# A perceiver layer on one core: first weighing chunk by query tile, and the stage behind the cross attention staggered by batch

## The diff under test

At the turn from scores to weighing, the last score chunk, its maximum, the exponent, the transposes, the parts and the product of weighing chunk 0 go by query tile (`tiles`), and their order on the engines is interleaved. The transposes of the attention result, the `wo` product, the layer norm, the transposes of h and the `wv` product go by batch or tile in one interleaved order. The result of batch 0 is transposed inside batch 1's weighing. The four weights of that stage are loaded by SyncE into other memory and some earlier; GpSimd makes low parts in four pieces of 128x512 and VectorE makes that of `awv`. The ternary work of units 8 to 11 begins one chunk earlier, and its unit 7 moves behind the first weighing chunk.

```diff
             def tp_of(u, q): ...       # chunk 0: tile q is transposed into bank q
+        ACCT = [pair(4), pair(0)]
+        HTT = [pair(6), pair(4)]
+        OUTB = (4, 5, 2, 3)
...
@@ SyncE
             for i in range(2, 32):
                 load_item(i)
+                if i == 26:
+                    sp.wait_ge(scores, 2 * (2 + B * CPB))
+                    sp.dma_start(wo_raw.rearrange("p c e -> p (c e)"), xwo).then_inc(wo_loaded, 16)
+                if i == 29:
+                    sp.wait_ge(pT_full, parts(1, 3))
+                    sp.dma_start(awk_raw.rearrange("p c e -> p (c e)"), awk).then_inc(awk_loaded, 16)
+            sp.wait_ge(val_lo, 2 * (2 * CPB - 1))
+            sp.dma_start(stage[:, 0, :, :].rearrange("p r d -> p (r d)"), awq).then_inc(awq_loaded, 16)
+            sp.wait_ge(val_lo, 2 * 2 * CPB)
+            sp.dma_start(stage[:, 1, :, :].rearrange("p r d -> p (r d)"), awv).then_inc(awv_loaded, 16)
...
@@ GpSimd
-            weight_low(3, 0, qT)
-            weight_low(4, 1, w0)
+            pool.wait_ge(wo_hi, 1)
+            for c in range(DC):
+                nc.gpsimd.tensor_tensor(wo[1][:, c, :], wo_raw[:, c, :], raw(wo[0][:, c, :]), ALU.subtract).then_inc(wo_lo, 1)
+            pool.wait_ge(awq_hi, 1)
+            ...                          # four pieces of awq
             inverse_root(pool, 1)
-            weight_low(5, 2, w1)
-            weight_low(6, 3, knT)
+            ...                          # four pieces of awk
@@ TensorE
-                transpose_probs(b, 0)
-                for u in range(PU):
+                transpose_probs(b, 0, (0,))
+                transpose_probs(b, 0, (1,))
+                weigh(b, 0, (0,))
+                transpose_probs(b, 1)
+                weigh(b, 0, (1,))
+                for u in range(1, PU):
                     if u + 1 < PU:
                         transpose_probs(b, u + 1)
                     weigh(b, u)
-                    if u == (7, 3)[b]:
+                    if u == (7, 2)[b]:
                         totals(1 + b)
-            transpose_round(pe, 4, a_norm, 0)
-            pe.wait_ge(w_lo, 4)
-            round_banks(pe, 5, range(4), fresh=4)
-            transpose_round(pe, 6, h_ready, T4)
-            pe.wait_ge(w_lo, 5)
-            round_banks(pe, 7, range(4), fresh=6)
-            pe.wait_ge(w_lo, 6)
-            round_banks(pe, 8, range(4))
-            pe.wait_ge(w_lo, 7)
+                    if b and u == 5:
+                        acc_transposes(0)
+            pe.wait_ge(wo_lo, DC)
+            wo_product(0)
+            acc_transposes(1)
+            wo_product(1)
+            wo_product(2)
+            h_transposes(0)
+            wo_product(3)
+            pe.wait_ge(awv_lo, 1)
+            pe.wait_ge(ht_lo, 1)
+            round_banks(pe, N1, (0,))
+            h_transposes(1)
+            round_banks(pe, N1, (1,))
+            pe.wait_ge(ht_lo, 2)
+            round_banks(pe, N1, (2, 3))
+            pe.wait_ge(awq_lo, DC)
+            round_banks(pe, N1 + 1, range(4))
+            pe.wait_ge(awk_lo, DC)
@@ ScalarE
-                exponent(b, 0)
+                exponent(b, 0, (0,))
+                probs_high(b, 0, (0,))
+                exponent(b, 0, (1,))
+                probs_high(b, 0, (1,))
                 exponent(b, 1)
-                values_high(b, 1)
-                probs_high(b, 0)
+                values_high(b, 1, (0,))
...
@@ VectorE
-                elif g in (24, 26):
-                    magnitudes(10 + (g - 24) // 2)
-                elif 28 <= g < 32:
+                elif g in (24, 25):
+                    magnitudes(g - 14)
+                elif 27 <= g < 31:
...
-                maxima(b)
-                values_low(b, 0)
-                weights_step(16 * b + CPB - 1)
-                probs_low(b, 0)
-                values_low(b, 1)
+                raw_scores(last, (0,))
+                maximum(b, 0)
+                values_low(b, 0, (0,))
+                raw_scores(last, (1,))
+                maximum(b, 1)
+                probs_low(b, 0, (0,))
+                values_low(b, 0, (1,))
+                probs_low(b, 0, (1,))
+                values_low(b, 1, (0,))
                 for u in range(PU):
...
+                    if u == 0:
+                        values_low(b, 1, (1,))
+                        weights_step(16 * b + CPB - 1)
...
-            round_dve(dve, 4)
-            layer_norm(dve, 1, 5)
+            tile_stats(dve, 1, 0)
+            acc_low(1)
+            tile_norm(dve, 1, 0)
+            ...                          # stats and norm of tiles 1 to 3, with h_low(0) before the norm of tile 2
```

More of the change, by code:

```diff
@@ L30 @@
 PU = CPB + 1
+PN = PU + 1
 def perceiver_layer(nc, x, ctx, ctxT, consts, small, xwq, xwk, xwv, xwo, awq, awk, awv, awo,
@@ L76, in perceiver_layer @@
         w1 = slot(W1_SLOT)
-        kT = slot(HT_SLOT)
+        wo = slot(Q_SLOT)
+        kT = [[vn[v][:, 2 * b:2 * b + 2, :].rearrange("p a (h n) -> p (a h) n", n=L) for v in range(2)] for b in range(B)]
         kv = [w1, w0]
@@ L136, in perceiver_layer, with tp_of, tp_block, pair @@
         PV = ps[:, 6:8, :]
-        TOT = ps[:, 4, 0:UNITS]
+        def tp_of(u, q):
+            if u == 0:
+                return ps[:, q, :].rearrange("p (k n) -> p k n", n=P)
+            return TPb[u % 2][:, :, q * P:(q + 1) * P]
+        def tp_block(u, tiles):
+            return TPb[u % 2] if len(tiles) == QT else tp_of(u, tiles[0])
+        TOT = ps[:, 4, 0:UNITS]
+        def pair(n):
+            return ps[:, n:n + 2, :].rearrange("p a (h n) -> p (a h) n", n=L)
+        ACCT = [pair(4), pair(0)]
+        HTT = [pair(6), pair(4)]
+        OUTB = (4, 5, 2, 3)
         spare = wt8[:, UNITS - 2:UNITS, :].rearrange("p a n -> p (a n)").bitcast(bf16)
@@ L147, in perceiver_layer @@
         out_stored = sem("out_stored")
+        wo_loaded = sem("wo_loaded")
+        awq_loaded = sem("awq_loaded")
+        awv_loaded = sem("awv_loaded")
+        awk_loaded = sem("awk_loaded")
+        wo_hi = sem("wo_hi")
+        wo_lo = sem("wo_lo")
+        awq_hi = sem("awq_hi")
+        awq_lo = sem("awq_lo")
+        awv_hi = sem("awv_hi")
+        awv_lo = sem("awv_lo")
+        awk_hi = sem("awk_hi")
+        awk_lo = sem("awk_lo")
+        acc_full = sem("acc_full")
+        kt_hi = sem("kt_hi")
+        kt_lo = sem("kt_lo")
+        o_full = sem("o_full")
+        ht_full = sem("ht_full")
+        ht_hi = sem("ht_hi")
+        ht_lo = sem("ht_lo")
         pool_init = sem("pool_init")
@@ L250, in perceiver_layer @@
                   (PX, None, w0, None)]
-        HALF = [half[n] for n in (0, 1, 0, 1, 1, 0, 1, 0, 1, 0, 0)]
-        N1, N2 = 4, 10
+        HALF = [half[n] for n in (0, 1, 0, 1, 0, 1, 0, 0)]
+        N1, N2 = 4, 7
         Q1T, K1T = w0, w1
@@ L264, in splits_before @@
             return sum(4 for r in ROUNDS[:n] if r[0] not in (PX, PR))
-        def xupds_before(n):
-            return sum(4 for r in ROUNDS[:n] if r[0] == PX)
         def banks_free(pe, n, m):
[L270 to L282, removed]
+            if n in (2, 3):
+                pe.wait_ge(lo_done, splits_before(n - 2) + m + 1)
+            elif n == N2 - 1:
+                pe.wait_ge(v1_done, m + 1)
         def split(pe, n):
@@ L331, in tile_stats @@
             else:
-                dve.wait_ge(full, fulls_before(n) + t + 1)
-                nc.vector.tensor_tensor(x_sb[:, t, :], x_sb[:, t, :], HALF[n][:, t, :], ALU.add).then_inc(x_upd, 1)
+                if which == 1:
+                    dve.wait_ge(o_full, t + 1)
+                else:
+                    dve.wait_ge(full, fulls_before(n) + t + 1)
+                bank = OUTB[t] if which == 1 else t
+                nc.vector.tensor_tensor(x_sb[:, t, :], x_sb[:, t, :], ps[:, bank, :], ALU.add).then_inc(x_upd, 1)
                 dve.wait_ge(x_upd, T4 * (which - 1) + t + 1)
@@ L446, in _ @@
             weight_low(2, 2, w0)
-            weight_low(3, 0, qT)
-            weight_low(4, 1, w0)
+            pool.wait_ge(wo_hi, 1)
+            for c in range(DC):
+                nc.gpsimd.tensor_tensor(wo[1][:, c, :], wo_raw[:, c, :], raw(wo[0][:, c, :]), ALU.subtract).then_inc(wo_lo, 1)
+            pool.wait_ge(awq_hi, 1)
+            for c in range(DC):
+                nc.gpsimd.tensor_tensor(w1[1][:, c, :], KSRC[0][:, c, :], raw(w1[0][:, c, :]), ALU.subtract).then_inc(awq_lo, 1)
             inverse_root(pool, 1)
-            weight_low(5, 2, w1)
-            weight_low(6, 3, knT)
+            pool.wait_ge(awk_hi, 1)
+            for c in range(DC):
+                nc.gpsimd.tensor_tensor(knT[1][:, c, :], awk_raw[:, c, :], raw(knT[0][:, c, :]), ALU.subtract).then_inc(awk_lo, 1)
             inverse_root(pool, 2)
@@ L487, in score, with transpose_probs, weigh @@
                     last.then_inc(scores, 1)
-            def transpose_probs(b, u):
-                pe.wait_ge(probs_ready, PU * b + u + 1)
+            def transpose_probs(b, u, tiles=range(QT)):
```

(119 more changed lines are left out.)

44 lines of the change are left out of this document (29 added, 15 removed).

## The computation

```python
x = x + xattn(layernorm(x))
#   q, k_new, v_new = h @ wq.T, h @ wk.T, h @ wv.T
#   k, v = concat(ctx, k_new), concat(ctx, v_new)
#   softmax(q @ k.T / sqrt(512)) @ v @ wo.T
x = x + attn(layernorm(x))
#   linear attention, 16 heads of 32, chunks of 64: q, k, v = h @ wq.T, h @ wk.T, h @ wv.T
#   q = (q @ fq1.T + b) * (q @ fq2.T + b), k likewise; causal (q k.T) v; rms norm; @ wo.T
x = x + ffn(layernorm(x))
#   ternary weights, 8-bit activations, silu(gate) * up, Walsh-Hadamard transform, down
```

## Baseline

| what | before |
|---|---|
| time, median of 3 (us) | 490.13 |
| the profiled execution: its own time / span in the trace (us) | 492.32 / 490.5 |
| TensorE matmul busy (us) | 425.5 |
| VectorE busy (us) | 341.7 |
| ScalarE busy (us) | 218.9 |
| GpSimd busy (us) | 84.1 |
| share of TensorE in the chain that ended last | 63% |
| granted TensorE clock, 270 to 300 us (share of full) | 0.79 |

### Its profile

How to read it: one execution, slowest core, us unless ns; L and a number is a source line. 1 busy time by engine, 2 the same in 40 slices (tenths; PEclk the granted TensorE clock), 3 DMA queues, 4 the chain that set the end, 5 groups by cost and what they waited for, 6 DMA issues and landing times.

```text
span 490.5 us, 5782 instructions
## 1 busy us (share of the span) xinstructions
PE 425.5 (87%) x2278; PEld 333.1 (68%) x2278; DVE 341.7 (70%) x471; ACT 218.9 (45%) x332; POOL 84.1 (17%) x57
## 2 busy tenths in 40 slices
PE   5599999959999999959999673999985967889786
PEld 4488988838888888748888562887762733546573
DVE  4224466958987699695799278023898689999962
ACT  1433465464765334466663701133554234356152
POOL 2720000000000000000001736000000015944800
PEclk8699999998999999979999795999995879999979
DMA  8914055554944466654444202000000000000001
GB/s 317 420 77 152 21 171 192 210 198 173 319 195 171 172 257 257 258 193 151 171 172 171 86 1 86 0 1 0 2 2 0 1 0 0 1 2 23 21 3 43
DMA packets 9099, 57.52 MB, mean 117 GB/s; under 512 B 1008, under 2 KB 1264, under 8 KB 2416
## 3 DMA queue, kind: packets, MB, share of 16 engines
q1 hardware_dynamic: 7200, 43.52, 24.1%
q10 hardware_dynamic: 1872, 13.63, 7.4%
HBM read 56.10 MB, written 1.05 MB: 117 GB/s over the span
## 4 chain that ended last, share of the span: by engine, by line
PE 63%; DVE 22%; ACT 6%; issue 4%; POOL 3%; DMA 2%; SPq 0%; ACTq 0%; DVEq 0%
PE ps L484 19%; PE ps L295 17%; PE ps L507 15%; DVE wst L393 3%; POOL arena L442 3%; DVE wst L1153 2%; DVE wst L392 2%; PE ps L679 2%; DVE wt L1060 2%; DMA wst<-in_xattn_wq 2%; PE ps L494 2%; PE ps L660 2%; PE ps L639 2%; DVE arena L1005 1%; DVE pT L1028 1%
## 5 line engine op out<-in xcount | busy, mean ns | idle before, releaser
L507 PE MATMUL ps<-arena,pT 128*128 128x512 f32 x408 | 100.3, 403 | 5.3 <-DVE pT L1028 5.3
L748 ACT CAST arena<-stage 128x1024 fp32r<-128x1024 f32 x64 | 64.0, 1048 | 82.0 <-PE ps L484 43.1
L484 PE MATMUL ps<-arena 128*128 128x512 f32 (+1 forms) x432 | 93.4, 378 | 0.0
L295 PE MATMUL ps<-arena 128*128 128x512 f32 x336 | 82.8, 409 | 11.2 <-DVE arena L320 5.9
L507 PEld LDWEIGHTS ps<-arena,pT 128*128 128x128 f32 x408 | 77.6, 194 | 21.8 <-DVE pT L1028 6.0
L484 PEld LDWEIGHTS ps<-arena 128*128 128x128 f32 x432 | 77.8, 188 | 14.9
L295 PEld LDWEIGHTS ps<-arena 128*128 128x128 f32 x336 | 66.7, 200 | 26.6 <-issue 6.6
L442 POOL TENSOR_TENSOR arena<-wst,arena 128x2048 fp32r<-128x2048 f32 x7 | 33.5, 4796 | 243.3 <-ACT arena L726 243.3
L320 DVE TENSOR_TENSOR arena<-ps,arena 128x512 fp32r<-128x512 f32 x32 | 21.3, 688 | 65.5 <-ACT arena L314 65.5
L1005 DVE TENSOR_TENSOR arena<-stage,arena 128x1024 fp32r<-128x1024 f32 x32 | 37.7, 1220 | 12.8 <-ACT arena L748 12.8
L314 ACT CAST arena<-ps 128x512 fp32r<-128x512 f32 x32 | 17.9, 591 | 64.1 <-PE ps L295 41.2
(11 more groups left out here) (109 smaller groups left out, 532.1 us busy)
## 6 DMA issues: line engine op xcount, KB each, us to landing
stage<-in_ctxT SPq DMA_DIRECT2D x16, 1024.0 KB, 4.8
stage<-in_ctx SPq DMA_DIRECT2D x16, 1024.0 KB, 4.8
wst<-in_ffn_gate SPq DMA_DIRECT2D x4, 1024.0 KB, 8.7
wst<-in_ffn_up ACTq DMA_DIRECT2D x4, 1024.0 KB, 4.9
wst<-in_ffn_down ACTq DMA_DIRECT2D x4, 1024.0 KB, 5.5
x_sb<-in_x SPq DMA_DIRECT2D x4, 256.0 KB, 3.2
wst<-in_xattn_wq SPq DMA_DIRECT2D x1, 1024.0 KB, 8.3
wst<-in_xattn_wk SPq DMA_DIRECT2D x1, 1024.0 KB, 10.3
```

The costliest lines, as they stand in the source:

```text
L295: last = nc.tensor.matmul(HALF[n][:, m, :], a[u][:, c, m * P:(m + 1) * P], b[v][:, c, :], start=(c == 0 and j == 0), stop=(c == DC - 1 and ...
L484: last = nc.tensor.matmul(S[s % 2][:, q, 0:n], qT[u][:, c, b * L + q * P:b * L + (q + 1) * P], keys[v][:, c, :], start=(c == 0 and j == 0) ...
L507: last = nc.tensor.matmul(PV[:, q, :], pT[u % 2][m][:, t, q * P:(q + 1) * P], vals, start=(u == 0 and t == 0 and j == 0), stop=(u == CPB a ...
L748: nc.scalar.copy(kv[i % 2][0][:, 2 * s:2 * s + 2, :], KSRC[i % 2][:, 2 * s:2 * s + 2, :]).then_inc(kv_hi, 1)
```

## A guess before measuring

The prediction took TensorE to bound the kernel nearly everywhere in the cross attention. Its sum was 490 - 13 (turns) - 15 (stage behind) + 4 (new stalls) = 466 us, with a range of 459 to 474.

## Measured

Faster: a run takes 5.4% less time than it did.

The changed kernel takes 464.18 us, the median of four runs (463.44 to 465.63), against 490.54 us for the kernel before beside it (489.46 to 492.72): a ratio of 0.9461 with a 95% interval of 0.942 to 0.9501. It is 26.4 us faster; the forecast was 466, in a range of 459 to 474.

What follows compares the result with a forecast made beforehand.

Steps and rivals of the forecast that it cites:

- The turn: Scores to weighing in cross attention, both batches: working by tiles shortens TensorE's idle time and slow clock, winning 13 us.
- the idle time: Between scores and weighing: TensorE idles 6.4 us of 8.2; about 1.5 us would stay, so 4.9 us are won.
- The upper bound of 1.9 us: First 24 weighing matmuls after the gap, 7.32 us against 5.46 later: up to 1.9 us of slow clock, 1.6 taken.
- The stage behind: Behind the cross attention: interleaved products cover hand-overs and GpSimd no longer holds the h work, winning 15 us.
- three idle times, 12.4 us: TensorE's waits of 2.90, 4.49 and 5.04 us behind the cross attention, of which 11 us were taken as won.
- a part of 4 us: Behind the cross attention: some 4 us more from transposes moved and matmuls running at the full clock.
- What is given back: Both weighing passes: busy VectorE loses its gap and ScalarE and VectorE may wait for unit 11, 4 us of new stalls.
- The way to the other side: Both weighing passes: VectorE over 1.5 us behind in each of 18 chunks, 28 us, ending at 492 us; slower given 0.03.

## Afterwards

### Why the prediction came close, and which terms were mis-sized

The main cause of the 26.4 us (490.5 to 464.2) is that TensorE, which sets the pace, no longer stands still at two kinds of places: at the turn from scores to weighing, and between the rounds behind the cross attention. Taken back one by one, the order of the stage behind is worth about 13 us (the kernel with that order put back took 478.1 us, a ratio to the kernel before of 0.973 against 0.946), and the order of the turns about 7 us (472.4 us beside 491.9 for the kernel before, a ratio of 0.961). About 6 us are left with both orders put back (486.2 us beside 491.9): the weights' earlier loads and smaller low parts and the ternary work one chunk earlier, which no run takes apart. By the intervals of the ratios each of the three is known to 2 or 3 us. The clock is part of these: with idle matmuls put into the old kernel's waits, and every wait kept, it took 484.2 us, 7.8 less.

**The turn** was forecast at 13 us for both batches: 4.9 of idle time and 1.6 of slow clock in each. The trace shows 5.5 and 5.4, together 10.9 us. The mechanism held; the term mis-sized was the idle time. The kernel before did not stand idle for 6.4 us at batch 0's turn but for 5.99, as its two groups of transposes took 1.1 us each and not 0.87:

```profile
104.78 1.10 PE L494 MATMUL ps<-cst,sraw 128*128 128x128 f32 x8 [2.73 <-ACT sraw L761]
106.19 1.09 PE L494 MATMUL ps<-cst,sraw 128*128 128x128 f32 x8 [0.31 <-ACT sraw L761]
110.24 7.32 PE L507 MATMUL ps<-arena,pT 128*128 128x512 f32 x24 [2.95 <-DVE pT L1028]
```

And 2.31 us stay, taken as 1.5: TensorE waits 1.59 us for tile 1's exponent and another 0.72 us for the exponent of chunk 2, which ScalarE makes only behind the high part of chunk 1's probabilities and the second half of chunk 1's values. That second wait was not in the sum. So 3.7 us of idle time were won in batch 0 and not 4.9. The clock gave about what was expected: the first 24 matmuls fell from 7.32 to 2 x 2.99 us, each of the two with the tail of its last matmul, and to 5.73 us where idle matmuls filled the waits. The upper bound of 1.9 us came from setting 7.32 against 5.46, the chunk's share of the chain; the timeline has 5.71 us for that chunk, which leaves 1.6.

**The stage behind** was forecast at 15 us and gave 20.7, of which 0.9 is work that moved ahead of it (42 us instead of 63 from the last weighing to the first feature map). Here the prediction was too low in two terms. It counted three idle times, 12.4 us, and took 11 as won; there were two more, 0.85 us and 1.50 us, and of all 14.8 us only 0.9 remained:

```profile
277.15 12.89 PE L295 MATMUL ps<-arena 128*128 128x512 f32 x48 [0.85 <-DVE arena L320]
...
292.40 0.66 PE L306 MATMUL ps<-cst,acc 128*128 128x128 f32 x4 [1.50 <-DVE acc L343]
```

The clock was worth more than a part of 4 us: idle matmuls alone shortened this stage from 62.7 to 58.2 us. As the reason for the long waits the prediction named GpSimd holding the h work, rightly: beside a whole low part the normalisation of the last tile took 4.71 us on VectorE, beside a quarter 1.48, against 0.54 alone. With whole rounds but small pieces, the two waits of 4.49 and 5.04 us were 1.26 and 2.45.

**What is given back** was forecast at 4 us and came to about 3.3: 1.82 us in batch 0 and 1.46 in batch 1 (2.33 less 0.87 of moved transposes). The reason given, that VectorE's ternary work loses the gap that it filled, was right for batch 0: with the ternary form of three units cut to an eighth of its columns the two waits of 0.89 and 0.39 us vanished and the stretch was 1.83 us shorter, and with the turn put back they vanished too. Of batch 1's 1.46 us, 0.74 stand before chunk 2, where the kernel's timeline points to the order that the prediction named: ScalarE stands 2.75 us, as it may load unit 11 only behind VectorE's ternary form of unit 7, and is then late with the exponents. Another 0.24 us stand before chunk 3, where VectorE's two low parts of values took 3.58 us beside GpSimd's pieces of `wo` instead of 2.35. With the turn put back ScalarE loads unit 11 without that wait, and TensorE's waits are gone as well; but this puts back all of the turn, and no run took one of the two causes away alone, so this stays argued:

```profile
213.96 2.35 DVE L1162 SCALAR_TENSOR_TENSOR wt<-wst,thr,tern 128x2048 fp8e4<-128x2048 f32 x1
...
216.33 0.33 ACTq L818 DMA_DIRECT2D wst<-in_ffn_down  x1
216.76 2.00 ACT L832 CAST arena<-stage 128x1024 fp32r<-128x1024 f32 x2 [2.75 <-DVE wt L1162]
...
221.15 1.09 PE L543 MATMUL ps<-cst,sraw 128*128 128x128 f32 x8 [0.51 <-ACT sraw L845]
```

**The way to the other side**, VectorE falling behind by over 1.5 us in every chunk, did not come. (28 us of stalls against 28 us won would have ended at 490 us, not at the 492 that the prediction named.) In batch 0 TensorE waited at two chunks only, since the steps behind these are short of its 6.34 us (2.27 + 2.35 + 1.22 = 5.8 us for a sum of magnitudes, two low parts of values and one of probabilities). In batch 1 the steps with the ternary forms of units 8 to 11 came 6.99 us apart, longer than TensorE's 6.34, and cost 0.47 us by the starts of the chunks (a wait of 0.20 us before chunk 7), as VectorE had got ahead before them.

So the time came 2 us below the forecast: 2 us less were won at the turns, 5 us more in the stage behind (without the moved work), 0.7 us less were given back, and the untouched rest took 0.9 us longer, which no run explains. That the total came so near is in part luck, as the misses at the turns and in the stage behind pull in opposite directions.

**The clock.** Before the change the window from 270 to 300 us had a granted clock of 0.79, behind TensorE's idle times there, and 1.00 after it; the same weighing group took 7.3 us behind a gap and 5.7 us without. The Trainium skill, "TensorE: Matmul & The Clock Gate", Part 1, states that the array runs at one of two levels, 1.2 or 2.4 GHz, depending on how busy it has recently been. By that rule a mean of 0.79 is a mixture of the two, and filling the waits should give the time back; the run with idle matmuls agrees, with 1.00 in all three windows and 7.8 us.

**VectorE beside GpSimd.** In the kernel before, these are VectorE's normalisation of a tile alone and that of the next tile beside a whole low part on GpSimd:

```profile
291.81 0.54 DVE L343 TENSOR_SCALAR acc<-x_sb,mv,rstd 128x512 f32<-128x512 f32 x1
...
292.72 9.13 POOL L442 TENSOR_TENSOR arena<-wst,arena 128x2048 fp32r<-128x2048 f32 x2
292.79 4.71 DVE L343 TENSOR_SCALAR acc<-x_sb,mv,rstd 128x512 f32<-128x512 f32 x1 [0.44 <-POOL rstd L326]
```

After the change the same operation stands beside pieces of a quarter:

```profile
278.86 5.65 POOL L500 TENSOR_TENSOR arena<-awk_raw,arena 128x512 fp32r<-128x512 f32 x4
278.93 1.48 DVE L371 TENSOR_SCALAR acc<-x_sb,mv,rstd 128x512 f32<-128x512 f32 x1 [0.67 <-POOL rstd L350]
...
282.21 1.23 DVE L1131 TENSOR_TENSOR arena<-ps,arena 128x1024 fp32r<-128x1024 f32 x1
```

An operation of 0.54 us lasts about as long as GpSimd's instruction beside it: 4.71 us where one whole low part takes 4.57 (9.13 / 2), or 1.48 where one piece takes 1.41 (5.65 / 4). The low part of h, which reads PSUM and memory, keeps its 1.23 us beside the same GpSimd work. The Trainium skill, "SBUF — State Buffer", section "Who interferes with whom", states that VectorE and GpSimd share a pair of ports: against a VectorE instruction in a two-port mode, which a `tensor_scalar` can enter, whoever issues first gets the pair for the whole instruction and the other is fully blocked, while a VectorE instruction with at most one input in SBUF and in no two-port mode is spared. The trace agrees: the normalisation, a `tensor_scalar`, is held until GpSimd's instruction ends, and the low part of h, with one input in SBUF, is not. That the normalisation runs in such a mode is read from this and not shown by itself.

### What to carry to other kernels

A wait of the engine that sets the pace can cost more than its length: the work behind runs slower until the clock is back, here nearly 8 us beside some 26 us of waits at three places, so count both when a gap is closed. Not every wait does it: with the 1.59 and 0.72 us that the change leaves at the turn, the granted clock of the window from 90 to 120 us is 1.00. When a gap is closed, ask who used it: VectorE's ternary step had been free there, and its backlog cost 1.8 us afterwards in the first batch. And where GpSimd must work beside a latency chain of VectorE, cut its instructions small: the same low parts in quarters cut an operation in the chain from 4.7 to 1.5 us.

### What the runs showed of the hardware that was not expected

Filling the waits with idle matmuls was nearly free of cost: 103 pairs of them stand in eight waits of the kernel before, and behind each of them TensorE stood idle for 0.15 to 0.83 us before the real work came, so none of it was held up. And the cut of GpSimd's low parts seems to have a price: a whole one took 4.57 us while VectorE was held back (9.13 for two) and 5.3 us beside VectorE's ternary work (10.67 for two), four pieces of `awk` 5.65 us, and the four of `wo` 7.03 us where VectorE worked beside them without a break. No run cut the same low part both ways at the same place.
